# A perceiver layer on one core: the end of the cross attention and the order of the integer transposes

**Trace summary.** The page is one execution under the profiler, slowest core; times in us unless marked ns, Lnnn a source line. Parts: engine busy times, 40 slices in busy tenths (PEclk is TensorE's granted clock), DMA queues, the critical chain, the costliest instruction groups (busy, mean ns, idle before and its releaser), DMA issues.

```text
span 2396.5 us, 48032 instructions
## 1 busy us (share of the span) xinstructions
PE 2354.0 (98%) x16489; PEld 1850.2 (77%) x16490; DVE 1705.6 (71%) x3487; ACT 1922.3 (80%) x4937; POOL 506.1 (21%) x593
## 2 busy tenths in 40 slices
PE   7999999999999999999999999999999999999897
PEld 5787787787787787787787787787777777777574
DVE  5777777777777777777777777777777777776455
ACT  4888888888888888888888888888888888888525
POOL 2131131131131131131131131132122122120000
PEclk9999999999999999999999999999999999999998
DMA  6544444444544444444444444444444444443610
GB/s 179 131 105 105 129 107 106 132 104 106 132 105 106 129 108 105 126 111 106 118 119 106 117 120 106 117 119 106 117 120 106 115 117 110 110 118 86 236 41 10
DMA packets 180780, 272.07 MB, mean 114 GB/s; under 512 B 61063, under 2 KB 94343, under 8 KB 173111
## 3 DMA queue, kind: packets, MB, share of 16 engines
q1 hardware_dynamic: 175638, 264.53, 41.7%
q10 hardware_dynamic: 4896, 4.46, 0.6%
HBM read 104.83 MB, written 9.05 MB: 48 GB/s over the span
## 4 chain that ended last, share of the span: by engine, by line
PE 96%; DVE 1%; ACT 1%; DMA 1%; issue 0%; POOL 0%; SPq 0%; ACTq 0%; DVEq 0%
PE ps_proj L1184 23%; PE ps_proj L1152 22%; PE ps_unit L1244 16%; PE ps_out L1269 15%; PE ps_tile L1222 11%; PE ps_out L1222 5%; PE ps_unit L1321 1%; PE ps_out L1321 1%; DMA ctx_raw<-in_ctx 1%; PE ps_proj L1321 0%; ACT probs L679 0%; POOL ctx_lo L597 0%; PE ps_proj L1290 0%; PE ps_tile L1321 0%; ACT ps_tile L688 0%
## 5 line engine op out<-in xcount | busy, mean ns | idle before, releaser
L679 ACT ACTIVATE probs<-ps_unit 128x512 f32<-128x512 f32 x1552 | 936.5, 604 | 341.3 <-PE ps_unit L1244 341.1
L904 DVE TENSOR_REDUCE block_neg_max<-ps_tile 128x1 f32<-128x512 f32 x1046 | 721.0, 690 | 343.7 <-PE ps_tile L1222 317.3
L688 ACT ACTIVATE ps_tile<-ps_tile,block_neg_max 128x512 f32<-128x512 f32 x1046 | 701.0, 670 | 13.3 <-DVE block_neg_max L904 13.3
L1244 PEld LDWEIGHTS ps_unit<-q_stack,k_stack 98*128 98x128 f32 x3104 | 588.8, 190 | 133.0 <-ACT probs L679 4.3
L1244 PE MATMUL ps_unit<-q_stack,k_stack 98*128 98x256 f32 x3104 | 627.6, 284 | 1.4 <-ACT probs L679 1.3
L614 POOL TENSOR_TENSOR o_acc<-o_acc,alpha_cols 128x256 f32<-128x256 f32 x196 | 140.5, 737 | 1709.8 <-DMA alpha_cols<-rows 1678.8
L904 DVE TENSOR_REDUCE block_neg_max<-ps_out 128x1 f32<-128x512 f32 x522 | 360.1, 690 | 167.7 <-PE ps_out L1222 154.5
L1222 PE MATMUL ps_tile<-k_stack,q_stack 96*128 96x512 f32 x1046 | 423.7, 405 | 5.3 <-DMA k_stack<-k_lo 2.7
L1269 PE MATMUL ps_out<-probs,v_sb 128*32 128x256 f32 x6272 | 360.4, 382 | 1.6 <-ACT probs L679 1.6
L688 ACT ACTIVATE ps_out<-ps_out,block_neg_max 128x512 f32<-128x512 f32 x522 | 349.7, 670 | 2.4 <-DVE block_neg_max L904 2.4
L1269 PEld LDWEIGHTS ps_out<-probs,v_sb 128*32 128x32 f32 x6272 | 195.1, 110 | 153.9 <-issue 36.6
(11 more groups left out here) (183 smaller groups left out, 2198.4 us busy)
## 6 DMA issues: line engine op xcount, KB each, us to landing
k_stack<-k_hi SPq DMA_DIRECT2D x784, 128.0 KB, 2.4
ctx_raw<-in_ctx SPq DMA_DIRECT2D x49, 1024.0 KB, 5.3
k_stack<-k_lo SPq DMA_DIRECT2D x392, 128.0 KB, 2.4
alpha_cols<-rows SPq DMA_DIRECT2D x196, 128.0 KB
weight_raw<-in_w_gate_up SPq DMA_DIRECT2D x22, 256.0 KB, 4.6
turned_stats<-stats_t SPq DMA_DIRECT2D x98, 48.0 KB, 4.5
q_stack<-turned_stats SPq DMA_DIRECT2D x196, 8.0 KB, 2.0
integer_weights<-weight_int ACTq DMA_DIRECT2D x22, 128.0 KB, 2.0
```

What stands on the lines that cost most here:

```text
L679: nc.scalar.activation(probs[:, unit % SLOTS, :], unit_bank(h, s), ACT.Exp).then_inc(unit_exped, 1)
L688: nc.scalar.activation(tile_banks[tile % 3], tile_banks[tile % 3], ACT.Exp, bias=block_neg_max[:, eta, tile_column(s):tile_column(s) + 1], ...
L904: nc.vector.tensor_reduce(block_neg_max[:, (r - 1) % 2, tile_column(s):tile_column(s) + 1], tile_banks[tile % 3], AX.X, ALU.max, negate=Tr ...
L1244: last = nc.tensor.matmul(unit_bank(h, s)[:, T * j:T * (j + 1)], k_stack[(h - 3) % KEPT][0:ROWS + 2, head, P * kt:P * (kt + 1)], q_stack[0 ...
```

**Timings so far.**

| | before |
|---|---|
| median of 3 runs | 2401.94 us (2399.02 to 2409.35) |
| the profiled execution's own time | 2398.34 us |
| its span | 2396.5 us |
| PE, PEld, DVE, ACT, POOL busy | 98%, 77%, 71%, 80%, 21% |
| mean granted TensorE clock | 0.993 |
| granted clock at 2250 to 2260, 2270 to 2280, 2360 to 2370 us | 0.84, 0.83, 0.67 |
| four score matmuls (two units) back to back, late | 0.53 us |
| landing of the gate integers, 1408 KB | 6.6 us |
| landing of `wo`, `wq_down`, `wc` | 4.9, 12.5, 23.0 us |

**Computes.**

```python
x = x + xattn(layernorm(x), ctx)      # 256 queries, 25088 keys, 512 wide, 16 heads of 32
x = x + attn(layernorm(x))            # causal, 256 tokens, latents of 64 per head, rotary positions
x = x + ffn(layernorm(x))             # 512 -> 1408 -> 512, 8-bit fake quantisation

def xattn(q_in, ctx):                 # wq, wk, wv, wo: 512 x 512
    q, k, v = heads(q_in @ wq.T), heads(ctx @ wk.T), heads(ctx @ wv.T)
    return merge(softmax(q @ k.T * 32 ** -0.5) @ v) @ wo.T

def ffn(x):
    xq = act_quant(x)                 # one scale for the whole tensor: its largest magnitude
    h = act_quant(silu(xq @ weight_quant(w_gate).T) * (xq @ weight_quant(w_up).T))
    return h @ weight_quant(w_down).T # weight scales by row
```

**Modification.** It acts on the last two halves and on what follows the loop.

- The units of the last two halves come in another order, so that two units complete the four heads of one key tile, and the values of a half are computed in pieces between the units. The last half's second part goes to another PSUM bank, and its addition and division are done in chunks of 256 columns.
- The inverse sums are spread along the free axis by four VectorE copies and turned by eight TensorE transposes, instead of a way through HBM.
- `wo` and `wq_down` are loaded during the last turns of the loop, the gate integers a little later in the same queue, and `wc` after the projection with `wo`; their buffers lie in other places.
- Four groups of integer transposes instead of eight stand in the last halves, six instead of four behind the projection, eight instead of three down groups ahead of the feed-forward projections, and three instead of six behind them.
- The scaling of the feed-forward input is done by VectorE instead of ScalarE.

```diff
@@ -362,17 +366,17 @@
             return groups
 
         TURNS = len(turn_groups())
-        GATE_TURNS = sum(group[0][0] is gate_q for group in turn_groups())
-        EARLY_TURNS = 3 * GATE_TURNS // 2
-        FIRST_TURNS = TURNS - IT // 2 - 1
-        def gate_turn(h, s):
-            n = STEPS * (h - HALVES - 1) + s - STEPS // 2 if isinstance(h, int) else -1
-            return n // 3 if n >= 0 and n % 3 == 0 and n // 3 < GATE_TURNS else None
+
+        GATE_TURNS = sum(group[0][0] is gate_q for group in turn_groups()) // 2
+        EARLY_TURNS = 2 * GATE_TURNS + 2
+        FIRST_TURNS = TURNS - 3
+
...
+        def late(n):
+
+            return n >= HALVES - 2
+
+        def unit_place(n, s):
+            return (s % 2, s // 8, s % 8 // 2) if late(n) else (*pair_of(s), s % KT)
+
         def unit_slot(n, jp, a, kt):
-            return (STEPS * n + 8 * jp + 4 * a + kt) % SLOTS
+            return (STEPS * n + (8 * a + 2 * kt + jp if late(n) else 8 * jp + 4 * a + kt)) % SLOTS
+
+        def out_bank(n, a):
+
+            return 1 if n == HALVES - 2 or n == HALVES - 1 and a == 1 else 0
 
 
...
@@ -465,11 +480,6 @@
                     need(sync, weight_steps, WEIGHT_STEPS * (m - 1))
                     sync.wait_ge(ones_landed, 16 * KEPT)
                     sync.dma_start(weight_raw[:], w_gate_up[m - 1]).then_inc(weight_landed, 16)
-                if isinstance(h, int) and h == HALVES + 1:
-                    sync.wait_ge(unit_scored, STEPS * (HALVES - 2))
-                    sync.wait_ge(weight_stored, 16 * 2 * IT)
-                    load_integers(0, gate_q)
@@ -526,29 +536,25 @@
                     for a in range(2):
                         spread_row(rows_dram, 2 * eta + a, alpha_landed[eta])
 
+                if h == HALVES:
+                    sync.wait_ge(v_projected, 2 * (HALVES - 2))
+                    sync.dma_start(wo_sb[:], wo).then_inc(wo_landed, 16)
+                    sync.wait_ge(k_projected, 2 * HALVES)
+                    sync.dma_start(down_sb[0][:], wq_down).then_inc(q_down_landed, 16)
+                if h == HALVES + 1:
+                    sync.wait_ge(unit_scored, STEPS * (HALVES - 2))
+                    sync.wait_ge(weight_stored, 16 * 2 * IT)
+                    load_integers(0, gate_q)
+
             halves(sync, half)
-            sync.wait_ge(sums_inverted, 1)
-            for b in range(4):
-                sync.dma_start(
-                    bass.AP(tensor=inverse_dram.tensor, offset=32 * b, ap=[[P, 2 * STEPS], [1, 32]]),
-                    stats_t[32 * b:32 * (b + 1), 0:32]).then_inc(inverse_stored, 16)
+            for n in range(HALVES - KEPT, HALVES):
+                for late_pairs in range(2):
+                    sync.wait_ge(k_stacked[late_pairs][n % KEPT], stacked_count(n))
+            sync.dma_start(x1[:], x).then_inc(x_again, 16)
             sync.wait_ge(v_projected, 2 * HALVES)
-            sync.dma_start(wo_sb[:], wo).then_inc(wo_landed, 16)
-            sync.wait_ge(inverse_stored, 16 * 4)
-            sync.wait_ge(out_scaled, 2 * HALVES)
-            for chunk in range(C):
-                spread_row(inverse_dram, chunk, inverse_landed)
-            sync.wait_ge(unit_scored, STEPS * HALVES)
-            load_integers(1, up_q)
...
+            sync.dma_start(down_sb[1][:], wk_down).then_inc(k_down_landed, 16)
 
             sync.wait_ge(blocks_zeroed, 1)
-            sync.dma_start(down_sb[0][:], wq_down).then_inc(q_down_landed, 16)
...
-            sync.dma_start(down_sb[1][:], wk_down).then_inc(k_down_landed, 16)
+            sync.wait_ge(unit_scored, STEPS * HALVES)
+            load_integers(1, up_q)
             sync.wait_ge(pair_used, 8 * HALVES)
             sync.dma_start(down_sb[2][:], wv_down).then_inc(v_down_landed, 16)
             sync.dma_start(down_raw[:], w_down).then_inc(ffn_landed, 16)
-            sync.dma_start(wc_sb[:], wc).then_inc(wc_landed, 16)
             for at, clip in enumerate((clip_x, clip_down)):
                 sync.dma_start(small[:, 16 + at:17 + at], clip.partition_broadcast(P)).then_inc(ffn_landed, 16)
+
+            sync.wait_ge(attended_projected, QT)
+            sync.dma_start(wc_sb[:], wc).then_inc(wc_landed, 16)
...
@@ -710,10 +720,10 @@
                 nc.scalar.activation(small[:, 56 + n:57 + n], ident[:, 0:1], function)
 
             load_table(0, ACT.Sqrt)
-            move_turns(0, 1)
+            move_turns(0, 2)
             act.wait_ge(root_asked, 2)
             nc.scalar.activation(small[:, 4:6], small[:, 2:4], ACT.Sqrt).then_inc(root_taken, 1)
-            move_turns(1, EARLY_TURNS - GATE_TURNS)
+            move_turns(2, EARLY_TURNS - GATE_TURNS)
 
             for i in range(3):
                 for j, bank in enumerate(latent_banks(i)):
@@ -746,11 +756,6 @@
             nc.scalar.activation(small[:, 4:6], small[:, 2:4], ACT.Sqrt).then_inc(root_taken, 1)
             load_table(3, ACT.Silu)
             move_turns(EARLY_TURNS - GATE_TURNS + 2, FIRST_TURNS - GATE_TURNS)
-            act.wait_ge(x_turned, 1)
-            act.wait_ge(x_inverse_made, 1)
-            for b in range(2):
-                nc.scalar.activation(x_rounded[:, 2 * b:2 * b + 2, :].rearrange("p c t -> p (c t)"), ps_unit[:, b, :],
-                                     ACT.Copy, scale=small[:, 26:27]).then_inc(x_scaled, 1)
             act.wait_ge(scales_made, 1)
             for it in range(IT):
                 act.wait_ge(ffn_up_projected, it + 1)
@@ -891,7 +896,14 @@
                 dve.wait_ge(out_scaled, 2 * (half_done + 1))
                 nc.vector.tensor_tensor(o_acc[:, chunks, :].rearrange("p c t -> p (c t)"),
                                         o_acc[:, chunks, :].rearrange("p c t -> p (c t)"),
-                                        ps_out[:, 0, :], ALU.add).then_inc(out_added, 2)
+                                        ps_out[:, out_bank(half_done, 0), :], ALU.add).then_inc(out_added, 2)
+
+            def divide(chunks, added):
+
+                dve.wait_ge(inverse_made, 1)
+                dve.wait_ge(out_added, added)
+                nc.vector.tensor_tensor(o_acc[:, chunks, :], o_acc[:, chunks, :], inverse_cols[:, chunks, :], ALU.mult
+                                        ).then_inc(out_divided, 1)
 
             def half(h, r, m):
                 eta = r % 2
...
@@ -954,18 +966,20 @@
                         dve.wait_ge(sums_updated, HALVES)
                         dve.wait_ge(turned_stored, 16 * HALVES)
                         own(nc.vector.reciprocal(stats[:, 0:2, :], row_sum[:]))
-                        nc.vector.transpose(stats_t[:, 0:32], stats[:, 0:2, :].rearrange("p k n -> p (k n)")
-                                            ).then_inc(sums_inverted, 1)
+                        for late_pairs in range(2):
+                            dve.wait_ge(k_stacked[late_pairs][(HALVES - 1) % KEPT], stacked_count(HALVES - 1))
+                        for chunk in range(C):
+                            first = HG * QT * (chunk % 2)
+                            sums = stats[:, chunk // 2, first:first + HG * QT].rearrange("p (j t) -> p t j", t=QT)
+                            last = nc.vector.tensor_copy(inverse_wide[:, chunk, :, :, :],
+                                                         sums.unsqueeze(3).to_broadcast([P, QT, HG, DH]))
+                        last.then_inc(sums_spread, 1)
...
-                    n = gate_turn(h, s - 1)
-                    if n is not None:
-                        dve.wait_ge(gate_turned, n + 1)
-                        nc.vector.tensor_copy(turn_target(n), turn_source(n)).then_inc(gate_t_made, 1)
                     if r in (1, 2) and s >= 14 - r and weight_round(m):
                         weight_step(m, 3 * (r - 1) + s - 14 + r)
 
-            dve.wait_ge(out_added, 2 * HALVES)
-            nc.vector.tensor_tensor(o_acc[:], o_acc[:], alpha_cols[:], ALU.mult).then_inc(out_divided, 1)
-            def residual(projected):
+
+            def move_gate(first, last):
+
+                for n in range(first, last):
+                    dve.wait_ge(gate_turned, n + 1)
+                    nc.vector.tensor_copy(turn_target(n), turn_source(n)).then_inc(gate_t_made, 1)
+
+            dve.wait_ge(inverse_turned, 1)
+            nc.vector.tensor_copy(inverse_cols[:].rearrange("p c t -> p (c t)"), ps_tile[:].rearrange("p b n -> p (b n)")
+                                  ).then_inc(inverse_made, 1)
+            add_out(HALVES - 2)
+            move_gate(0, GATE_TURNS // 2)
+            divide(slice(0, 2), 2 * (HALVES - 1))
+            move_gate(GATE_TURNS // 2, GATE_TURNS)
+            dve.wait_ge(out_scaled, 2 * HALVES)
+            for a in range(2):
+                chunk = 2 + a
+                dve.wait_ge(pair_used, 8 * (HALVES - 1) + KT * (a + 1))
+                nc.vector.tensor_tensor(o_acc[:, chunk, :], o_acc[:, chunk, :],
+                                        ps_out[:, out_bank(HALVES - 1, a), T * a:T * (a + 1)], ALU.add
```

(195 more changed lines are left out.)

15 lines of the change are left out of this document (7 added, 8 removed).

**Forecast.** The prediction took the steady loop as PE-bound and untouched, with the change acting only behind 2227 us. Gains of 5.7 us (cross attention's end), 0 and 0.8 us (feed-forward part) summed to -6.5 us: 2395.5 us, range 2389.5 to 2401.

**Effect.** New time over old: 0.9966, so close to no change.

| | before | after |
|---|---|---|
| median of 18 runs each | 2403.45 us | 2395.63 us |
| range | 2395.73 to 2410.41 us | 2390.26 to 2402.07 us |
| span of the profiled execution | 2396.5 us | 2395.2 us |
| its mean granted clock | 0.993 | 0.991 |

The ratio is 0.9966, with a 95% interval of 0.9955 to 0.9977: 8.2 us faster. The two profiled spans differ by 1.3 us only, because the execution profiled before had one of the best clocks of its kernel (0.986 to 0.993 over 58 runs) and the one after did not (0.989 to 0.995 over 18). Stages must therefore be compared one by one.

A forecast was written before the change was run, and what follows sets the result against it.

The forecast's parts named there:

- largest term: End of the cross attention: projection ends at 2256 us, 8.2 us earlier without new waits; 5.7 us left after them.
- the gain at the end of the cross attention: Behind 2227 us, last two halves through the projection: 5.7 us gained after subtracting new waits.
- 8.2 us from computing the values in pieces between the scores: Last two halves: values in small groups between scores, projection's end at 2256 us instead of 2264.2.
- 2.5 us of new waits: Last two halves: TensorE loses about 1.5 us for the inverse sums and about 1 us for the gate integers.
- the exponentials would end where they did: Last two halves: exponentials still end near 2249 us, since TensorE does more ahead of them.
- four projection records: End of the cross attention: only twelve of sixteen projection records, about 5.3 us, were to stand behind the exponentials.
- The two new waits: TensorE, last two halves: about 1.5 us for the reciprocal's four copies, about 1 us for gate integers issued about 2238 us.
- The feed-forward part ahead of its projections: Before the first projection: eight instead of three down groups copied, 0.57 us each, eating the quicker rounding's gain: 0.
- Behind the projections, 0.8 us: Feed-forward part: ScalarE's scaling no longer behind copies until 2383.76 us; 0.8 of 1.6 us counted, VectorE and halved TensorE clock limiting.
- the way named for a slower kernel: Gate load queues among weight transfers, lands after 20 us; TensorE stands about 16 us, giving about 2411 us; slower: chance 0.03.

**Why the time came out as predicted, and why not for the reasons given.**

The forecast, 2395.5 us, met the measured 2395.63 us by luck in the number: its largest term was too large, another was too small, and it had no term for the clock.

The main cause is that both parts of the change shorten the path behind the loop. Between the profiled executions the end of the cross attention is 2.0 us shorter (37.23 to 35.19 us) and the feed-forward part 3.7 us (37.75 to 34.01). Of the measured 8 us, 4.6 ± 0.8 are left when the kernels are compared at equal mean granted clock over all runs (± stands for two standard errors). At equal clock the kernel before with the new feed-forward part alone was 1.8 ± 0.9 us faster, and the change with its feed-forward part put back 1.3 ± 0.9 us; the two do not add up to 4.6 with certainty (1.5 ± 1.4 us are left over). The other 3 us or so go with the clock: the runs of the change had a mean granted clock of 0.9918, those of the kernel before 0.9900, and a line through all runs gives 1.75 us for 0.001. The border between the two shares is not sharp, since a stretch at half clock that the change itself removes counts with the clock.

Point by point:

- The prediction put the gain at the end of the cross attention at 5.7 us: 8.2 us from computing the values in pieces between the scores, less 2.5 us of new waits. It was 2.0 us between the two profiled executions. With the executions of the other kernels, three with the old end took 37.2 to 38.8 us between the last exponential of the maximum pass (the mark) and the end of the projection, and four with the new one 34.1 to 35.2: 2.0 to 4.6 us gained. The step that failed is that the exponentials would end where they did, but for the new waits. They ended 27.3 us after the mark instead of 22.4. What was left out is that TensorE, now with all the values among the units, sets the pace: ScalarE waited 9.5 us for its scores instead of 5.4. Each quarter block took 1.00 us instead of a quarter of 3.59, and the first half block ran mostly at half clock (3.49 us for 32 records). Also, four projection records, 1.91 us, began when the last exponentials had only 0.4 us left, and were counted as running beside them.
- The two new waits were put at 1.5 and about 1 us and measured 1.49 and 0.83. The first was sized well. The second came out by two misses: the gate integers were issued at 2235.8 us and not 2238, and took 9.6 us to land and not 6.6. In two other executions of the same order TensorE did not wait for them at all.
- With the transposes of the inverse sums moved four units later the first wait went and the second was 0.6 us longer; the time at equal clock changed by 0.0 ± 1.1 us. That TensorE is the bound rests on ScalarE's waits and on the chain of waits, not on this.
- The feed-forward part ahead of its projections was put at no gain, because five more copies would eat what VectorE's scaling saves. The start was about the same (13.4 us after the layer norm's first addition before, 14.0 in the change), but by other terms: there are three more down copies and not five, and a pair of groups of up integers that the sum did not have. With the scaling back on ScalarE the projections started 2.6 us later still and the kernel lost 3.4 ± 1.1 us. With the new part but without the pair they started after 12.0 us, with the old part and the pair after 15.7.
- Behind the projections, 0.8 us were forecast from ScalarE's scaling being free of copies. The scaling did start 1.6 us sooner after the last maximum (2.73 to 1.10 us), and the first down matmul 0.7 us sooner (3.30 to 2.62). But the whole stretch from the layer norm to the last scaling shrank by 3.7 us. In the profiled execution of the change the projections ran at full clock from their first matmul; in two others, the one with those transposes moved and the one with extra matmuls, the first four took 1.03 us, at half clock, and the whole stretch still took 34.0 us. So the place of the full clock is not what carries the gain, and how the rest of the 3.7 us comes about is open.
- The gate load did not queue behind the weights for 20 us, the way named for a slower kernel: it landed after 9.6 us and TensorE waited 0.83 us for it.
- The clock was missing altogether: the sum holds no term for a change of the mean granted clock.

What stays open is why the change raises the granted clock. All six kernels with some part of it had a mean clock of 0.9915 to 0.9924, the kernel before with and without extra matmuls 0.9897 and 0.9900. Among runs taken together it is so too: 0.9918 to 0.9924 against 0.9906, and 0.9915 and 0.9920 against 0.9894. But where the half-clock stretches fall differs between executions. One place is regular in the traces: from 2250 to 2260 us, where the whole last value block stood, the clock was 0.83 or 0.84 in the three executions with the old end and 1.00 in the five with the new one. Eight matmuls behind the value projection of the second attention did not remove the half-clock stretch there; they only cost their own 3.5 us.

**What to carry to other kernels.**

When one engine takes work into the gaps of another, add up that engine's own work over the stretch before trusting the old end: it may be the new bound. A rearranged order and the engine that it frees belong together; here the new order with the scaling left on ScalarE was 3.4 us slower than the two together. Read the length of a stage from several executions: the same instructions at the end of the cross attention took 34.1 to 35.2 us. When times spread with the granted clock, compare kernels at equal clock over many runs, and check the method with an edit of known length before reading a few microseconds from it.

**What the runs showed of the hardware.**

The same instructions ran at full or at half clock in different executions. In the second attention the stretch at 0.50 was absent in the profiled execution before and in that with the feed-forward part alone, some 14 us long in the change, and some 20 us in the kernel before with extra matmuls; in the last of these TensorE had been busy 3.34 of 5 us just before it fell. In the last two halves it fell to 0.73 between 2225 and 2230 us in the change and stayed at 1.00 in the kernel before:

```profile
2225.00:2230.00 5.00, 4.03 (x36) 2.36 (x40) 2.26 (x16) 4.12 (x11) 0.00 (x0) 0.73 0.89 373
```

```profile
2225.00:2230.00 5.00, 3.67 (x46) 2.45 (x49) 2.79 (x16) 5.00 (x13) 0.00 (x0) 1.00 0.60 192
```

It falls there without the change too: in the kernel before with the feed-forward part alone, which has the old instructions in this stretch, the clock of the five microseconds from the last exponential of the maximum pass was 0.66, and a whole value block took 4.52 us instead of 3.59.

The Trainium skill's page "TensorE: Matmul & The Clock Gate", in its Part 1 under "What's actually happening", has two levels of the clock, 1.2 and 2.4 GHz, and a monitor of TensorE's activity that runs on freely and does not start anew with a kernel. The traces agree with two levels: stretches here are granted 0.50 or 1.00. That one program meets the lower level at different places fits a monitor that does not start anew with it. Over 58 runs of the kernel before the mean clock went from 0.986 to 0.993, and the mean time of the runs at 0.987 and 0.993 from 2408.6 to 2397.5 us, more than the change itself moves.
